# Cross-attention of a decoder layer: the place of the softmax division, the layout of the values, and the order of keys and statistics

### What does this kernel compute?

```python
x = x + attn(layernorm(x))                       # causal, one head of 256
# cross-attention: 16 heads of 16, keys and values from the context
qh, kh, vh = split_heads(q @ Wq.T + bq), split_heads(c @ Wk.T + bk), split_heads(c @ Wv.T + bv)
scores = einsum('bhqd,bhkd->bhqk', qh, kh) / sqrt(16)
attn = softmax(where(mask == 0, -1e9, scores))
x = x + merge_heads(einsum('bhqk,bhkd->bhqd', attn, vh)) @ Wo.T + bo
x = x + ffn(layernorm(x))                        # a shared expert and 8 routed ones, top 2
```

### What does the change do?

The values are stored as they come from the bias add, high and low part as whole rows of 256, in place of an interleaved order; the keys are loaded ahead of the values' store. The layernorm statistics of all tiles but the first four are taken once ahead of the loop. The exponentials go straight into c_prob (now two buffers, by t % 2) and are transposed undivided. The denominators come from a product with a block matrix of ones, of_head, into psE; VectorE takes the reciprocal of 128 x 512 of them and multiplies the attended values before they are split. The low parts of the shared weights move from VectorE to GpSimd.

```diff
-        vr = sb("vr", [KEYS, B, HT, DK, DT, 2], F32R, raw)
+        vr = sb("vr", [KEYS, B, 2, D], F32R, raw)
-        vb = sb("vb", [P, 2, EC, HT, DK, DT, 2], F32R, att)
+        vb = sb("vb", [P, 2, EC, 2, D], F32R, att)
 # sync
             sp.wait_ge(blank, 1)
-            sp.wait_ge(k_lo, 4)
+            sp.wait_ge(k_lo, 3)
             load_keys(0, 0)
             load_keys(0, 1)
+            sp.wait_ge(v_hi_c, B // 2)
+            sp.wait_ge(v_lo_c, B // 2)
+            for c in range(EC):
+                k0, k1 = c * KROWS, min((c + 1) * KROWS, KEYS)
+                sp.dma_start(v_dram[:, 0:k1 - k0, c].rearrange("b k s d -> k b (s d)"),
+                             f32(vr[k0:k1]).rearrange("k b s d -> k b (s d)")).then_inc(v_stored, 16)
 # gpsimd
-            normalise(0, 0, 0)
...
             rstd_of(0)
+            blank_keys()
+            shared_weight_lo(0)
+            shared_weight_lo(1)
+            shared_weight_lo(2)
             rstd_of(1)
-            blank_keys()
             blank_values()
+            rstd_ahead()
             queries_lo(0, 0)
 # scalar, exps
-                if t > 0 or not first_pair(p):
-                    act.wait_ge(xs_norm, nth(8, p, n - 2))
+                if t > 1 or not first_pair(p):
+                    act.wait_ge(et_done, 12 * p + 3 * (t - 1))
-                    last = a.activation(c_exp[:, f, h, :], ...
+                    last = a.activation(c_prob[:, t % 2, f, 0:KEYS, h], ...
 # scalar, out_hi
-                act.wait_ge(ot_done, nth(2, p, b))
-                copy(oT.hi[:, :, :], psO[:, :].rearrange("p (f q) -> p f q", f=DT)).then_inc(ot_hi, 1)
+                act.wait_ge(o_div, nth(2, p, b))
+                copy(oT.hi[:, :, :], o32[:, :, :]).then_inc(ot_hi, 1)
 # vector
+            def norm_stats_ahead():
+                for t in range(NT - TP):
+                    last = d.bn_stats(stats1[:, t, :], x[:, TP + t, :])
...
+                for t in range(NT - TP):
+                    last = d.bn_aggr(mv1[:, t, :], stats1[:, t, :])
...
             queries(0, 1)
+            dve.wait_ge(ld_x, 16)
+            norm_stats_ahead()
             shift(0, 0, 0)
-            sums(0, 0, 0)
...
+            def denominators_inv(p, b):
+                dve.wait_ge(dn_done, nth(2, p, b))
+                if b > 0 or not first_pair(p):
+                    dve.wait_ge(ot_lo, 2 * p + b)
+                d.reciprocal(o32[:, :, :], psE[:, :].rearrange("p (f q) -> p f q", f=DT)).then_inc(dn_inv, 1)
+
+            def divide(p, b):
+                dve.wait_ge(dn_inv, nth(2, p, b))
+                dve.wait_ge(ot_done, nth(2, p, b))
+                d.tensor_tensor(o32[:, :, :], psO[:, :].rearrange("p (f q) -> p f q", f=DT), o32[:, :, :],
+                                ALU.mult).then_inc(o_div, 1)
 # vector, loop over pairs
-                norm_stats(2 * i + 2, i + 1)
+                norm_apply_ahead(i + 1)
                 probs_lo(i, 0, 0)
-                norm_apply(2 * i + 2, i + 1)
...
                 probs_lo(i, 1, 2)
-                sums(i, 2, 1)
+                denominators_inv(i, 0)
                 self_add(i + 1, 1)
+                divide(i, 0)
                 norm_2_stats(i + 1)
                 shift(i, 3, 0)
...
                 shift(i + 1, 1, 0)
+                denominators_inv(i, 1)
+                shift(i + 1, 1, 1)
+                divide(i, 1)
                 out_lo(i, 1)
-                shift(i + 1, 1, 1)
                 out_add(i, 1)
 # tensor
+            def denominators(p, b):
+                pe.wait_ge(et_lo, nth(12, p, 6 * b + 5))
+                for f in range(DT):
+                    for c in range(EC):
+                        for n, w in enumerate((c_probT.lo, c_probT.hi)):
+                            last = t_.matmul(psE[:, f * S:(f + 1) * S], of_head[:, :], w[:, f * EC + c, :],
+                                      start=c + n == 0, stop=c == EC - 1 and n == 1)
+                last.then_inc(dn_done, 1)
             def attend(p, b, f):
                 if f == 0:
-                    pe.wait_ge(et_lo, nth(12, p, 6 * b + 5))
+                    denominators(p, b)
-                terms = [([vb[:, b, c, :, :, f, s].rearrange("p h d -> p (h d)") for s in range(2)], c_probT[:, f * EC + c, :]) for c in range(EC)]
+                terms = [([vb[:, b, c, s, f * P:f * P + P] for s in range(2)], c_probT[:, f * EC + c, :]) for c in range(EC)]
 # tensor, transpose_probs
-                    pe.wait_ge(xs_norm, nth(8, p, 2 * t + 1))
+                if n < 2:
+                    pe.wait_ge(xs_exp, nth(8, p, 2 * t + n))
+                if n == 0 and t == 2:
+                    pe.wait_ge(dn_inv, nth(2, p, 0))
+                if n == 0 and t == 0 and not first_pair(p):
+                    pe.wait_ge(dn_inv, 2 * p)
 # tensor, loop over pairs
                 attend(i, 0, 1)
+                scores(i, 3, 1)
                 transpose_probs(i, 2, 0)
-                scores(i, 3, 1)
                 transpose_x(2 * i + 3, 0)
```

More of the change, by code:

```diff
@@ L50, in build @@
     LN_ROUNDS = 2 * PAIRS
+    OWN_STATS = 1 + PAIRS
     with ExitStack() as ctx:
@@ L77, in build @@
         rstd = sb("rstd", [P, TP])
-        neg_half = sb("neg_half", [P, TP])
+        neg_half = sb("neg_half", [P, NT - TP])
+        stats1 = sb("stats1", [P, NT - TP, 6])
+        mv1 = sb("mv1", [P, NT - TP, 2])
+        var_eps1 = sb("var_eps1", [P, NT - TP])
+        rstd1 = sb("rstd1", [P, NT - TP])
         wait_carrier = sb("wait_carrier", [P, 1])
@@ L96, in build @@
         prob = sb("prob", [P, 2, 3 * P], F32, att)
+        raw_s = ExitStack()
+        s_raw1, s_raw3 = (sb(n, [P, DT, FS], F32, raw_s) for n in ("s_raw1", "s_raw3"))
+        s_raw2 = sb("s_raw2", [P, FT, D], F32, raw_s)
+        raw_s.close()
         q32 = sb("q32", [P, DT, NP], F32, att)
+        qT = Split("qT", [P, DT, NP], att)
         ident_b = sb("ident_b", [P, P], BF16, att)
@@ L111, in build @@
         row_inv = sb("row_inv", [P, TP], F32, att)
-        qT = Split("qT", [P, DT, NP], att)
         kT = sb("kT", [P, 2, DT, CTX], F32R, att)
         c_neg_max = sb("c_neg_max", [P, DT, HT], F32, att)
-        c_sum = sb("c_sum", [P, DT, HT], F32, att)
-        c_inv = sb("c_inv", [P, DT, HT], F32, att)
-        c_prob = sb("c_prob", [P, DT, KP, HT], F32, att)
+        c_prob = sb("c_prob", [P, 2, DT, KP, HT], F32, att)
+        row_i = sb("row_i", [P, 1], I32, att)
+        row_head_i = sb("row_head_i", [P, 1], I32, att)
+        row_head = sb("row_head", [P, 1], F32, att)
+        feat_head = sb("feat_head", [P, P], I32, att)
+        of_head = sb("of_head", [P, P], F32R, att)
+        o32 = sb("o32", [P, DT, S], F32, att)
         raw = ExitStack()
@@ L134, in build @@
         kb = sb("kb", [P, 2, 2, DT, HT, KEYS], F32R, att)
-        vb = sb("vb", [P, 2, EC, HT, DK, DT, 2], F32R, att)
-        c_exp = sb("c_exp", [P, DT, HT, KEYS], F32, att)
+        vb = sb("vb", [P, 2, EC, 2, D], F32R, att)
         c_probT = Split("c_probT", [P, DT * EC, S], att)
         oT = Split("oT", [P, DT, S], att)
-        s_raw1, s_raw3 = (sb(n, [P, DT, FS], F32, att) for n in ("s_raw1", "s_raw3"))
-        s_raw2 = sb("s_raw2", [P, FT, D], F32, att)
         att.close()
@@ L177, in build @@
         psY = [psE, psO]
-        v_dram = nc.dram_tensor("v_dram", (B, KP, HT, DK, DT, 2), F32, kind="Internal").ap()
+        v_dram = nc.dram_tensor("v_dram", (B, KROWS, EC, 2, D), F32, kind="Internal").ap()
+        V_STORES = EC + 1
         ld_w, ld_ctx, ld_small, ld_x0, ld_x = (sem(n) for n in ("ld_w", "ld_ctx", "ld_small", "ld_x0", "ld_x"))
@@ L196, in build @@
             sem(n) for n in ("ln_stats", "ln_mv", "ln_var", "ln_rstd", "xn_ready"))
+        ln1_stats, ln1_mv, ln1_var, ln1_rstd = (sem(n) for n in ("ln1_stats", "ln1_mv", "ln1_var", "ln1_rstd"))
         xt_done, xt_hi, xt_lo = sem("xt_done"), sem("xt_hi"), sem("xt_lo")
@@ L207, in build @@
         kb_loaded, vb_loaded = ([sem(f"{w}b_loaded{b}") for b in range(2)] for w in "kv")
-        xs_done, xs_max, xs_exp, xs_sum, xs_inv, xs_norm = (
-            sem(n) for n in ("xs_done", "xs_max", "xs_exp", "xs_sum", "xs_inv", "xs_norm"))
+        xs_done, xs_max, xs_exp, dn_done, dn_inv, o_div = (
+            sem(n) for n in ("xs_done", "xs_max", "xs_exp", "dn_done", "dn_inv", "o_div"))
         et_done, et_hi, et_lo = sem("et_done"), sem("et_hi"), sem("et_lo")
@@ L269, in _ @@
             sp.wait_ge(setup_pool, 1)
-            sp.dma_start(v_dram[:, KEYS:KP].rearrange("b k h d f s -> k b (h d f s)"),
+            sp.dma_start(v_dram[:, KEYS - KP:, EC - 1].rearrange("b k s d -> k b (s d)"),
                          rep(zeros[:, :], 1, [KP - KEYS, B, 2 * D])).then_inc(v_stored, 16)
[L272 to L275, removed]
             def load_keys(p, b):
@@ L289, in load_values @@
                 for h in range(HT):
-                    sp.dma_start(f32(vb[h:P:HT, b, :, h, :, :, :]).rearrange("p c d f s -> p c (d f s)"),
```

(104 more changed lines are left out.)

20 lines of the change are left out of this document (3 added, 17 removed).

### What did one profiled run look like?

One profiled execution on the slowest core, in us unless ns is written; L12 is line 12 of the kernel. 1 busy time (PEld: TensorE's weight loads), 2 busy tenths in 40 slices (PEclk: granted clock), 3 DMA queues, 4 the chain that ended last, 5 costly groups with the idle time before them and its releaser, 6 DMA issues.

```text
span 582.6 us, 8597 instructions
## 1 busy us (share of the span) xinstructions
PE 499.7 (86%) x2926; PEld 437.9 (75%) x2926; DVE 310.8 (53%) x752; ACT 248.2 (43%) x559; POOL 183.8 (32%) x120
## 2 busy tenths in 40 slices
PE   3596468979887978796869899999999999999996
PEld 3484357868786968695748789878898789978896
DVE  0679266765677567756451549633354334633233
ACT  1273054455345435445432854424433633424431
POOL 1004521251213420351210344422543344422632
PEclk9798679989899989988778999999999999999999
DMA  7600310010001000004000300010000000010001
GB/s 229 220 1 1 104 29 13 0 24 8 15 0 21 3 21 0 15 7 136 21 0 29 117 2 1 1 36 2 1 1 20 16 0 0 0 38 0 1 2 36
DMA packets 25355, 17.01 MB, mean 29 GB/s; under 512 B 12801, under 2 KB 24177, under 8 KB 25329
## 3 DMA queue, kind: packets, MB, share of 16 engines
q1 hardware_dynamic: 25329, 16.68, 9.7%
HBM read 12.00 MB, written 3.41 MB: 26 GB/s over the span
## 4 chain that ended last, share of the span: by engine, by line
PE 44%; issue 24%; POOL 12%; DVE 7%; ACT 7%; SPq 3%; DMA 1%; POOLq 1%; DVEq 0%; ACTq 0%
POOL hT_lo L418 7%; PE psO L237 5%; PE psO L239 5%; PE psO L238 5%; ACT c_exp L505 4%; PE psS L238 4%; PE psS L237 4%; PE psS L239 4%; PE psE L1224 3%; POOL hT_lo L414 3%; POOL c_prob L370 2%; PE psM L237 2%; PE psS L1210 2%; PE psM L239 2%; PE psM L238 2%
## 5 line engine op out<-in xcount | busy, mean ns | idle before, releaser
L418 POOL TENSOR_TENSOR hT_lo<-act,hT_hi 128x1024 fp32r<-128x1024 f32 x32 | 77.7, 2434 | 90.3 <-ACT hT_hi L431 90.3
L370 POOL TENSOR_TENSOR c_prob<-c_exp,c_inv 128x616 f32<-128x616 f32 x32 | 43.1, 1369 | 134.6 <-DVE c_inv L823 80.3
L431 ACT ACTIVATE hT_hi<-act 128x1024 fp32r<-128x1024 f32 (+1 forms) x48 | 44.0, 917 | 66.6 <-PE psO L239 57.2
L1051 DVE SCALAR_TENSOR_TENSOR x<-psE,gate,x 128x256 f32<-128x256 f32 (+1 forms) x64 | 28.0, 479 | 70.7 <-PE psE L239 70.5
L505 ACT ACTIVATE c_exp<-psS,c_neg_max 128x77 f32<-128x77 f32 x256 | 57.6, 372 | 17.3 <-DVE c_neg_max L816 17.3
L1224 PE MATMUL psE<-ident,c_prob 128*128 128x128 f32 x160 | 30.9, 315 | 23.9 <-DVE c_probT_lo L670 17.1
L237 PE MATMUL psS<-xf_hi,e_w_lo 128*128 128x512 f32 (+1 forms) x128 | 50.5, 395 | 0.0
L238 PE MATMUL psS<-xf_lo,e_w_hi 128*128 128x512 f32 (+1 forms) x128 | 50.2, 392 | 0.0
L239 PE MATMUL psS<-xf_hi,e_w_hi 128*128 128x512 f32 (+1 forms) x128 | 49.8, 389 | 0.0
L670 DVE TENSOR_TENSOR c_probT_lo<-psE,c_probT_hi 128x512 fp32r<-128x512 f32 (+1 forms) x48 | 28.8, 599 | 32.9 <-ACT c_probT_hi L431 32.9
L431 ACT ACTIVATE c_probT_hi<-psE 128x512 fp32r<-128x512 f32 (+1 forms) x48 | 26.1, 543 | 42.0 <-PE psE L1224 42.0
(11 more groups left out here) (213 smaller groups left out, 1462.0 us busy)
## 6 DMA issues: line engine op xcount, KB each, us to landing
e_raw<-in_L_ffn_ew SPq DMA_DIRECT2D x16, 256.0 KB, 5.1
out_x<-x SPq DMA_DIRECT2D x4, 512.0 KB, 2.9
x<-in_x SPq DMA_DIRECT2D x1, 1536.0 KB, 9.1
s_raw<-in_L_ffn_sw SPq DMA_DIRECT2D x3, 512.0 KB, 9.6
vb<-v_dram SPq DMA_DIRECT2D x64, 20.0 KB, 2.0
v_dram<-vr SPq DMA_DIRECT2D x1, 1232.0 KB
kb<-kT SPq DMA_DIRECT2D x64, 19.2 KB, 1.9
ctx_raw<-in_ctx SPq DMA_DIRECT2D x1, 616.0 KB
```

The costliest lines, as they stand in the source:

```text
L370: g.tensor_tensor(c_prob[:, f, 0:KEYS, :].rearrange("p k h -> p h k"), c_exp[:, f, :, :], rep(c_inv[:, f, :], 2, [P, HT, KEYS]), ALU.mult) ...
L418: g.tensor_tensor(hT.lo[:, at, :], act32[:, e % 2, :, :], f32(hT.hi[:, at, :]), ALU.subtract).then_inc(ex_lo, 1)
L431: return a.activation(out, in_, ACT.Copy, scale=scale)
```

### How long did it take before?

| what | value |
|---|---|
| time, median of 3 runs | 583.67 us (580.92 to 585.35) |
| time of the profiled execution, its span | 584.4 us, 582.6 us |
| busy: PE, PEld | 499.7 us (86%), 437.9 us (75%) |
| busy: DVE, ACT, POOL | 310.8 us (53%), 248.2 us (43%), 183.8 us (32%) |
| L370 POOL c_prob, x32 | 43.1 us busy, 1369 ns each |
| L505 ACT c_exp, x256 | 57.6 us busy, 372 ns each |
| 120 to 270 us, L821 DVE c_sum, x22 | 17.4 us busy, 790 ns each |
| 120 to 270 us, PE busy | 127.7 us |
| 120 to 270 us, PE waits at L1224 for POOL c_prob, for DVE c_probT_lo | 6.4 us, 10.0 us |
| last DVE store of vr done, first kb landed, first scores | 60.8, 70.7, 70.8 us |

### What was predicted before the run?

TensorE, busy about 86%, sets the loop's pace, with chains that hold it up. Three passes at 4.2 us add 12.6, prologue and last pair take off 6: plus 7, so 590 us, range 571 to 602.

### What happened to the run time?

Slower: a run takes 2.5% more time than it did.

| kernel | median | ratio to before, 95% interval |
|---|---|---|
| before | 583.52 us | |
| changed | 597.76 us (596.99 to 598.54, 4 runs) | 1.0247, 1.0205 to 1.0289 |

A forecast was written before the change was run, and what follows sets the result against it.

The forecast's parts named there:

- a small gain in the prologue: Prologue: keys come earlier, but the statistics now stand before queries_lo; 3 us won.
- the last pair: Last pair of the kernel, which has no self attention: wins 3 us.
- the pass: One loop pass: 5.4 + 3.3 - 3 = 5.7 us, less about 1.5, gives 4.2 us more; three passes 12.6.
- Sample 0: First sample of a pair: VectorE's ones-product wait and reciprocal precede self_add and second layernorm; 5.4 us new idle, net.
- sample 1: Second sample of a pair: reciprocal behind shift(i+1, 1, 0), then shift, divide, split before project; 3.3 us later, net.
- The relief that I took off each pass: Loop pass: sums and POOL normalisation leave the path, about 3 us; VectorE work removed, about 1.5 us.
- TensorE's work: Per pair: contiguous weights save 7.0 us over 60 matmuls, 40 ones products add 4.7; net 2.3 us less.
- The strongest way to the other side: 512-column reciprocal at the subtractions' pace, 0.69 us: each pass loses 7 us, kernel ends near 570 us.
- The rival that did not hold alone: TensorE's 40 ones products per pair, 4.7 us, are what costs: up to 18.8 us over four pairs; no chance given.

### Why was the prediction right in direction and too small?

The main cause of the measured outcome, 14.2 us slower (583.5 to 597.8 us): the new division of the attended values put two VectorE instructions that wait for TensorE (the reciprocal behind the ones product, the product with the quotients behind attend) ahead of work that TensorE itself waits for. With only VectorE's order changed, in three places and with no instruction more or less, the kernel took 574.5 us, 23.3 us less, and the three loop passes took 161.0 us and not 183.9. The softmax part as a whole costs 36.8 us: with it undone and all else kept, the kernel took 561.0 us. What the other parts gain hides the rest of it.

- *Direction and place.* I forecast 590 us, slower, with the loss inside the loop passes and a small gain in the prologue. It was 597.8 us, inside the range of 571 to 602, but the move of 14.2 us is more than twice the 6 to 7 that I forecast. The three passes lost 17.1 us in all and the prologue gained 3.7, where I had 3. In the prologue TensorE's wait of 7.7 us for the keys is gone, but one of 10.7 us for the low part of the queries (queries_lo) has come: GpSimd stood idle for 6.3 us until VectorE had the statistics that are now taken ahead, and only then made queries_lo.
- *The steps that failed.* The largest term that was off is the last pair, where I took off 3 us and 0.5 us were added. I had named no cost of the reciprocal there. It stands ahead of the maxima of the last tile, ScalarE's exponentials wait for these, and ScalarE's copy of the next transposed probabilities stands behind the exponentials: TensorE's transposes waited 4.9 us at once, where the longest wait of theirs was 2.0 before. With a plain copy of 0.69 us in the reciprocal's place, that wait was 2.5 us and the last pair 3.2 us shorter; as the last pair also came out 2.2 us shorter where only the loop's order differed, the size of that gain is rough. The second is the pass, put at 4.2 us more; the three took 5.4, 6.5 and 5.2 us more, 4.5 us above the forecast in all. Sample 0 and sample 1 cost 0.3 us each more than forecast in every pass. The relief that I took off each pass (sums and GpSimd's division off the path, less work for VectorE), 4.5 us, was 4.2 in the third pass, 3.9 in the first and 2.8 in the second, where TensorE's clock also stayed low for longer. The last pair's 3.5 and the passes' 4.5, less the prologue's 0.7, are 7.3 us; on top of the forecast's 6.6 that is 13.9 of the 14.1 us between the two profiled executions.
- *TensorE's work.* I took the distance of 0.234 us between attend's matmuls, against 0.117 in project, for the price of strided weights, and it was. With the contiguous values alone the kernel took 568.1 us, 2.6% less than before, and attend's matmuls start every 0.12 us. The page "SBUF — State Buffer" of the Trainium skill, section "Door 1: The DMA port swizzle", says that SBUF has lines of 16 bytes and that an access which crosses to a new line pays. The old weights stepped by 16 bytes, one line per element, and the trace agrees: twice the time.
- *Sample 0.* I counted 5.4 us of new idle per pass ahead of the second layernorm's transposes, from a wait of 2.5 us for the ones product and a reciprocal of 4.2 us. The stretch from the self attention maximum to the normalisation grew by 5.7 us in the second pass (13.45 to 19.14), and the idle of 2.7 us and the reciprocal of 3.36 us do stand in it. That the size came out was partly luck, for a second chain ends almost as late: the product of the attended values with the inverse stands ahead of the statistics too, and it waits for attend's end. With a plain copy of 0.69 us in the reciprocal's place the normalised x came only 0.7 us earlier. With add and statistics ahead of both, and the reciprocal at its full length, the kernel took 585.3 us, 12.5 less.
- *Sample 1.* I counted 3.3 us; TensorE waited 3.9 us for the low part of the attended values (oT_lo) where it had waited 0.3. Again the reciprocal was not what came last. Starting it 3.7 us earlier brought 1.6 us of kernel time; putting the product ahead of the last maximum brought 9.2 us more, 8.1 of them seen in the loop passes.
- *The strongest way to the other side fell.* I held that with a reciprocal of 0.69 us the kernel would end near 570 us. With a copy of that length in its place it took 590.1 us. This is where the reasoning failed most clearly, though no term of the sum rests on it: a chain of durations stood in place of a chain of waits.
- *What I did not count.* TensorE also ran at a lower clock behind the new wait. The eight transposes behind it took 1.97 us in each pass, and 1.04 us in the kernel before and in the one with add and statistics moved ahead, where TensorE did not wait for them. In the second pass the granted clock was 0.50, the 1.2 GHz level, from 182 to 190 us, and that pass was 1.4 us longer than the third, whose clock was 0.94 and not 0.88 in the mean. In the kernel before, the matching stretch (161 to 185 us) stood at 1.00, but its whole pass had a mean of 0.94 as well, so the clock is a small part of the loss.
- *The rival that did not hold alone.* The 40 ones products per pair, 4.7 us of TensorE by the distance of 0.117 us, could have been the loss by themselves, 18.8 us over four pairs. But changes of order that leave them untouched took back 23.3 us. What they may cost beside that lies inside the 13.5 us between the best order (574.5 us) and the kernel without the softmax part (561.0 us), together with the reciprocals, the products and their waits. That sum was not taken apart by a run.

### What carries over to other kernels?

In an engine that runs its program in order, an instruction that waits for another engine can cost what its wait holds up, and hardly what it takes (in the loop passes here a reciprocal shorter by 2.7 us brought the next normalisation forward by 0.7): put behind it nothing that somebody else is waiting for, and before blaming a long instruction, ask what would come last if it were short. A change made of several parts should be timed in its parts: here a layout that gains 2.6% went out together with a new softmax that costs 36.8 us, and the sum looked like a bad idea as a whole.

### What did the runs show of the hardware?

- The reciprocal's price per column is not the slope between its smallest forms. In the kernel before 2 and 8 columns took 155 and 203 ns, 8 ns a column; in the changed one 512 columns took 3,353 ns, which with the 203 ns for 8 gives 6.3 ns a column. A copy of the same tile took 0.69 us. The page "VectorE: DVE Perf Modes" of the Trainium skill, section "First, the fixed hardware budget", has the reciprocal run as an iterated division with a repeat count of 8; that it is several times dearer per column than a copy agrees with the trace.
- Weights that step by 16 bytes double a product of 256 columns: 0.234 us from start to start, and 0.12 us once they are contiguous. The weights' layout alone did that; neither the moving operand nor the number of columns changed.
- ScalarE's exponentials written with a stride of 32 bytes instead of contiguously took about as long, 3.65 us for 16 in a row against 3.57 us, though the mean of one is listed at 445 ns against 372.
